# Attention in the mixing layers with unnormalised exponentials, their row sums inverted on 32 rows and widened by products, in a new order of steps

## The chip, the cores and the metric

One core of a Trainium2 chip runs the whole program. Times are device microseconds (us) from start to end of one execution. The engines are TensorE (PE), VectorE (DVE), ScalarE (ACT), GpSimd (POOL) and SyncE (SP, which issues the transfers). The metric is the median time of some runs.

## What is computed

The reference applies four layers to `x`, 32 sequences of 64 tokens with 256 channels (float32), with a context of the same shape. Layer 0 is a recurrent token mixer with 32 heads of 8 channels and a feed-forward part, layer 1 is cross-attention from `x` to the context with 16 heads of 16 channels, layer 2 is a small attention over channels, and layer 3 is two cross-attentions with 16 heads of 128 and an MLP. The change lies in layer 1:

```
scale = HEAD_DIM ** (-0.5)
a = _layer_norm(audio_kv, ln_gamma, ln_beta)
Q, K, V = hidden_states @ Wq.T, a @ Wk.T, a @ Wv.T      # each to (B, 16, 64, 16)
scores = jnp.einsum('bhtd,bhsd->bhts', Q, K) * scale
scores = jnp.where(mask, scores, -inf)
attn = jax.nn.softmax(scores, axis=-1)
out = jnp.einsum('bhts,bhsd->bhtd', attn, V)
out = out.transpose(0, 2, 1, 3).reshape(B, Tt, D) @ Wo.T
return hidden_states + jnp.tanh(gate) * out
```

## The kernel before, in words

The program has two blocks. `mixers` computes layers 0 to 2 (till 563 us), `attention_mlp` computes layer 3. The change touches `mixers` alone.

`mixers` takes 8 turns of 4 sequences each (256 tokens, two tiles of 128). The work of a turn is cut into five parts: **a** (layer 0 up to keys, values, receptance, decay and gate), **r** (the recurrence: for each of 8 dimensions TensorE spreads the values, VectorE multiplies and scans, GpSimd multiplies by the receptance), **s** (group norm, output, feed-forward, which ends in `x2`, layer 0's result), **b** (layer 1, which ends in `x3`) and **c** (layer 2, which ends in `x4`). For every engine each part is a generator of steps; `weave` takes the next step of a part for each letter of the strings in `TAKE`. So the order on an engine is a table written out by hand or by a program, and it interleaves five turns' parts: while layer 0 works on turn g+1, layer 1 is on turn g. No step is skipped or repeated. Between engines, semaphores named after steps (`PB.at(g, "heads")` and the like) say when a step's inputs are there. Two PSUM banks belong to each part: `B0` and `B1` to b, `R1` alone to s.

Layer 1 in a turn, with the lines of the profile:

- VectorE normalises the context's statistics (L952 to L957), ScalarE the tile; TensorE transposes it (L379) and `x2`, and makes keys, values and queries by `mm` (L373).
- Scores come in two halves of two row groups. For each half TensorE makes them (`ke`, `q1T`), VectorE scales and masks them (L1097), takes the maximum per row of 64 (L1102) and subtracts it (L1104); ScalarE takes the exponential (L891).
- VectorE then sums (L1109), inverts the 16 sums per partition (L1111) and multiplies the 1024 columns (L1113). TensorE transposes the result (L619, 8 of 128x128), ScalarE copies it (L895).
- TensorE multiplies with the values (`probs`, `v`), ScalarE copies the head outputs to `oT` (L898, the same memory as `x2T`), TensorE projects them (`wsq`, `x2T`), and VectorE adds them to `x2` with the gate (L1118), which gives `x3` and its statistics for part c.
- "mm" and "ml" are layer 2's two products of the context (`cn`, `w2l` and `w2l`, `cinb`); part c has two scores' steps (`mmT`, `mnT`), maxima (L1130), exponentials (L924, four instructions a half), a multiply on GpSimd (L1225), transposes (L686), `p`,`mlT` products and the sum (L1139).

```
yield f"softmax {i}"
ve.wait_ge(AB.sem, AB.at(g, f"exp {i}"))
ve.tensor_reduce(red[:, 1, rows[i]], p3[:, rows[i]], AX, ALU.add)
ve.drain()
ve.reciprocal(red[:, 2, rows[i]], red[:, 1, rows[i]])
ve.drain()
ve.tensor_tensor(p3[:, rows[i]], p3[:, rows[i]], over(red[:, 2, rows[i]]), ALU.mult)
```

Once, ahead of the turns, VectorE builds small matrices in `make_heads` (L969 to L977), and TensorE widens them ahead of turn 0's values (`widen_heads`).

Of the kernel before, what the change touches and what calls it, by code (L numbers as in the profile page):

```python
# [57 lines left out]
        "aaaaaaaaaaarrrarrarrarraarrasasaaasaarsrsraasbrsrsrarbbrbrbbabararaasaasabasrabsbbrbabsrbsrascrscrbb",  # L58
        "rbrarabcabrbaabrasaaascbasrcbsbrbcsbbrsabsrsrcarcrbbrbacrabarbrbsasbcaaaaabsabrscrbbcbabsrbscarsrscr",
        "brbbarabrcabrrbasbasaascasaacbrcbsabbrbbsbrsrcsrcarrbabrabcrbbarbarabacsaacsaabrscbrsbbbrsabbscrsrsr",  # L60
        "acrrbbarabcabbabrrbacascasabcabrsbbbsrbabrsrcscsrsrcbrbbrbrbrbcrbscsbscbsbbbsbbscsscbbbbbbcbccbcbbbb",
        "bcbccccc",
# [80 lines left out]
def mixers(nc, whole, alloc, sem, ps, k):  # L143
# [4 lines left out]
    with ExitStack() as stack:  # L148
# [4 lines left out]
        w2m = sb("w2m", [P, 2, E])  # L153
# [217 lines left out]
        def _(pe):  # L371
# [50 lines left out]
            def part_a(g):  # L422
# [62 lines left out]
                for m in HALVES:  # L485
                    last = mm(chan(A0)[:, m, :], dw2[:, m * P:(m + 1) * P], dl)
# [81 lines left out]
            def part_b(g):  # L568
# [1315 lines left out]
```

## Time and profile before

| | |
|---|---|
| median of 3 runs | 1618.05 us (1617.86 to 1618.66) |
| the profiled execution's own time | 1617.78 us |
| its span | 1616.0 us |
| PE busy | 1510.3 us (93%), 15633 instructions |
| DVE busy | 997.7 us (62%), 1702 instructions |
| ACT busy | 745.7 us (46%), 1355 instructions |
| POOL busy | 385.7 us (24%), 453 instructions |
| the mixers | 0 to 563.17 us |

The busy time of an engine is what its instructions took; register, semaphore and transfer-issuing instructions are not counted. A matmul's end is modelled, and matmuls overlap, so a mean duration of one times their count exceeds the busy time of the group. Idle time before an instruction is put down to the instruction that released it. "issue" is idle time in which the engine waited for nothing that the profile shows.

### The profile page before, as it was taken

The page shows a single profiled execution, that of the slowest core. Times are in us where ns is not written, and L with a number is a line of the kernel's source. Part 1 is how long each engine was busy: PE and PEld are TensorE (multiplying, and loading weights), DVE is VectorE, ACT ScalarE, POOL GpSimd, SP SyncE. Part 2 cuts the span into 40 slices and gives each one's busy share as a digit, 9 for nine tenths or more (in the row PEclk, how much of TensorE's full clock was granted, in tenths as well). Part 3 has the DMA queues.
Part 4 walks back from the last instruction along what each step waited for, and adds up shares of the span by engine and source line. Part 5 has one row for each costly group of instructions (what it writes and reads, how often), then busy time and mean ns, then how long its engine had stood idle before and what let it go on. Part 6 is the DMA issues. An engine that isn't in the chain of part 4 may idle for free.

```text
span 1616.0 us, 36339 instructions
## 1 busy us (share of the span) xinstructions
PE 1510.3 (93%) x15633; PEld 1283.8 (79%) x15633; DVE 997.7 (62%) x1702; ACT 745.7 (46%) x1355; POOL 385.7 (24%) x453
## 2 busy tenths in 40 slices
PE   7789999998977789999999999989999999999898
PEld 5466766766755678999999999879999999998797
DVE  4788989998895345555444444665544455455753
ACT  3446677678656433333333333543333333334522
POOL 3643553563441130220221122021022022130000
PEclk9899999999998999999999999999999999999999
DMA  7000000000001010100010000000000020000000
GB/s 195 8 8 15 1 15 15 2 14 8 8 1 50 2 66 2 34 15 20 34 35 1 34 34 30 6 34 2 34 34 34 2 86 34 2 1 2 1 27 27
DMA packets 26241, 39.25 MB, mean 24 GB/s; under 512 B 11777, under 2 KB 20833, under 8 KB 23521
## 3 DMA queue, kind: packets, MB, share of 16 engines
q1 hardware_dynamic: 26080, 36.94, 7.1%
q8 instruction: 123, 2.02, 0.5%
q14 instruction: 38, 0.30, 0.1%
HBM read 34.83 MB, written 2.10 MB: 23 GB/s over the span
## 4 chain that ended last, share of the span: by engine, by line
PE 59%; DVE 3%; ACT 1%; DVEq 1%; issue 0%
PE ps L1397 35%; PE ps L1438 11%; PE ps L1423 4%; PE ps L1506 4%; PE ps L1545 3%; PE ps L1412 2%; PE ps L1518 1%; DVE h_lo L1700 1%; PE ps L1405 1%; DVE xn L1691 1%; DVEq L1699 0%; DVE v L1736 0%; DVE xres L1719 0%; DVE st L1678 0%; DVE e L1750 0%
## 5 line engine op out<-in xcount | busy, mean ns | idle before, releaser
L1719 DVE TENSOR_TENSOR xres<-ps,xres 128x1024 f32<-128x1024 f32 x64 | 78.4, 1225 | 261.9 <-PE ps L1438 261.9
L1602 ACT ACTIVATE c_hi<-ps,hb 128x512 fp32r<-128x512 f32 x128 | 81.1, 685 | 268.2 <-PE ps L1423 268.2
L1369 POOL CAST w_hi<-early 128x512 fp32r<-128x512 f32 x60 | 34.5, 618 | 710.3 <-PE ps L1438 704.4
L1438 PE MATMUL ps<-w_hi,c_hi 128*128 128x256 f32 x512 | 144.5, 282 | 6.3 <-DVE c_lo L1710 6.3
L1397 PE MATMUL ps<-w_hi,ctx_hi 128*128 128x256 f32 x512 | 149.1, 291 | 1.3 <-ACT k3T L1620 1.3
L1736 DVE TENSOR_TENSOR v<-ps,vb 128x512 f32<-128x512 f32 x128 | 87.8, 690 | 94.5 <-PE ps L1397 94.5
L1438 PE MATMUL ps<-w_hi,c_lo 128*128 128x256 f32 x512 | 144.1, 281 | 0.0
L1397 PE MATMUL ps<-w_lo,ctx_hi 128*128 128x256 f32 x512 | 144.0, 281 | 0.0
L1438 PE MATMUL ps<-w_lo,c_hi 128*128 128x256 f32 x512 | 143.9, 281 | 0.0
L1397 PE MATMUL ps<-w_hi,ctx_lo 128*128 128x256 f32 x512 | 143.8, 281 | 0.0
L1208 POOL TENSOR_TENSOR work<-rT,work 128x512 f32<-128x512 f32 x64 | 85.0, 1330 | 168.9 <-DVE work L1030 150.8
L1710 DVE SCALAR_TENSOR_TENSOR c_lo<-ps,hb,c_hi 128x512 fp32r<-128x512 f32 x128 | 90.1, 745 | 53.5 <-ACT c_hi L1602 53.5
L1397 PE MATMUL ps<-h_hi,w_hi 128*128 128x512 f32 x256 | 108.5, 424 | 15.3 <-ACT qT L1613 7.6
L1620 ACT ACTIVATE k3T<-ps,hb 128x512 f32<-128x512 f32 x128 | 88.1, 689 | 54.3 <-PE ps L1397 54.3
L1613 ACT ACTIVATE qT<-ps,hb 128x512 f32<-128x512 f32 x128 | 87.9, 686 | 52.8 <-PE ps L1397 52.8
L1596 ACT COPY pT<-ps 128x512 f32<-128x512 f32 x64 | 37.7, 589 | 158.1 <-PE ps L1412 158.1
L1438 PEld LDWEIGHTS ps<-w_hi,c_hi 128*128 128x128 f32 x512 | 97.2, 190 | 9.5 <-DVE c_lo L1710 6.7
L1397 PE MATMUL ps<-ctx_hi,w_hi 128*128 128x512 f32 x256 | 101.9, 398 | 0.0
L1397 PE MATMUL ps<-h_lo,w_hi 128*128 128x512 f32 x256 | 101.6, 397 | 0.0
L1397 PE MATMUL ps<-ctx_lo,w_hi 128*128 128x512 f32 x256 | 101.6, 397 | 0.0
L1397 PE MATMUL ps<-ctx_hi,w_lo 128*128 128x512 f32 x256 | 101.3, 396 | 0.0
L1397 PE MATMUL ps<-h_hi,w_lo 128*128 128x512 f32 x256 | 101.1, 395 | 0.0
(270 smaller groups left out, 3908.7 us busy)
## 6 DMA issues: line engine op xcount, KB each, us to landing
early<-in_w SPq DMA_DIRECT2D x16, 1024.0 KB, 4.9
early<-in_vrows SPq DMA_DIRECT2D x16, 256.0 KB, 5.2
cin<-in_ctx SPq DMA_DIRECT2D x8, 256.0 KB, 3.2
cinb<-in_ctx SPq DMA_DIRECT2D x8, 256.0 KB, 2.7
xn<-in_fc SPq DMA_DIRECT2D x2, 1024.0 KB, 9.5
out<-xres SPq DMA_DIRECT2D x4, 512.0 KB, 2.9
xres<-in_x SPq DMA_DIRECT2D x1, 1792.0 KB, 9.8
wsq<-in_sq SPq DMA_DIRECT2D x1, 1280.0 KB, 7.4
```

Of the source, the lines that this page charges most:

```text
L1208: gp.tensor_tensor(pr[:, d % Q], rT[:], sc[:, d % 2], ALU.mult).then_inc(GR.sem, GR.one(f"read {d}"))
L1397: last = pe.matmul(out, a, b, start=n == 0, stop=n == len(every) - 1)
L1423: last = pe.matmul(ps[w * L:(w + 1) * L, BC + half, (hd * GJ + n) * L:(hd * GJ + n + 1) * L], v[rows, g % 2, n, at:at + L], pT[rows, hd, n ...
L1438: last = pe.matmul(ps[:, BO + t // 2, (t % 2) * E:(t % 2 + 1) * E], a[:, hd, at:at + P], b[:, pp, WO + hd * E:WO + (hd + 1) * E], start=hd ...
L1506: done = pe.matmul(ps[h * L:(h + 1) * L, BS + hd, t * SW:t * SW + L + 1], qT[:, hd, (2 * t + h) * L:(2 * t + h + 1) * L], kT[:, hd, place, :],
L1545: last = pe.matmul(ps[:, bank + t // 2, (t % 2) * E:(t % 2 + 1) * E], a[:, m % 2, t * P:(t + 1) * P], b[:, f, :], start=f == 0 and o == 0 ...
L1602: act.activation(c_hi[:, hd].rearrange("p (a x) -> p a x", a=2), ps[:, BC:BC + 2, hd * GT // 2:(hd + 1) * GT // 2], ACT.Identity, bias=hb[ ...
L1613: act.activation(qT[:, hd], ps[:, BA, :], ACT.Identity, bias=hb[:, pp, 0, hd:hd + 1])\
L1620: act.activation(kT[:, hd, :, 0:L], ps[:, BB, :].rearrange("p (b l) -> p b l", b=GB), ACT.Identity, bias=hb[:, pp, 1, hd:hd + 1]).then_inc ...
L1710: last = ve.scalar_tensor_tensor(c_lo[:, hd].rearrange("p (a x) -> p a x", a=2), ps[:, BC:BC + 2, hd * GT // 2:(hd + 1) * GT // 2], hb[:, ...
L1719: ve.tensor_tensor(xres[:, tiles(g), :], ps[:, BO:BO + 2, :].rearrange("p a (b x) -> p (a b) x", x=E), xres[:, tiles(g), :], ALU.add).then ...
L1736: ve.tensor_tensor(v[:, g % 2, 2 * half:2 * half + 2], ps[:, (BB, BA)[half], :].rearrange("p (t x) -> p t x", t=2), vb[:, pp:pp + 1, :].br ...
```

## The change

The multiply of the probabilities with the inverted sums goes. The exponentials are transposed and multiplied with the values as they are. The sums of both halves (32 per partition: 4 row groups x 2 channel halves x 4 sequences) are transposed by one product with the identity to 32 rows (partitions 64 to 95 of bank `B1`) x 128 columns; VectorE takes their reciprocal from there to the same partitions of `inverse`; four products with 0/1 matrices `to_heads` widen each head's inverse to its 16 channels in `B1`, in the layout of `oT`; and VectorE multiplies `oT` by them in place. `to_heads` lies in unused partitions of `dw2` and `w2m`, made once by four copies in `make_heads`. `probsT` waits for the sums as well, "out" for VectorE's product "o", "mm" for ScalarE's `oT`. The four strings of `TAKE` are new, with 16 more letters each for TensorE and VectorE.

```diff
@@ mixers @@
-        dw2 = sb("dw2", [DLORA, E])
+        dw2 = sb("dw2", [P, E])
...
+        SR = slice(L, L + 32)
+        to_heads = [dw2[SR, q * P:(q + 1) * P] for q in range(2)] + [w2m[SR, 1, q * P:(q + 1) * P] for q in range(2)]
...
-        red = sb("red", [P, 3, ROWS])
+        red = sb("red", [P, 2, ROWS])
+        inverse = sb("inverse", [P, P])
@@ tensor, part_b @@
                 for i in range(2):
                     yield f"turn {i}"
-                    pe.wait_ge(VB.sem, VB.at(g, f"probs {i}"))
-                    if i == 1:
+                    pe.wait_ge(AB.sem, AB.at(g, f"exp {i}"))
+                    if i == 0:
+                        pe.wait_ge(VB.sem, VB.at(g, "in 1"))
+                    else:
                         pe.wait_ge(AB.sem, AB.at(g, "probsT 0"))
...
                 last.then_inc(PB.sem, PB.one("heads"))
+                yield "sums"
+                pe.wait_ge(VB.sem, VB.at(g, "sums 1"))
+                mm(ps[SR, B1, 0:P], red[:, 1, :], eye[:]).then_inc(PB.sem, PB.one("sums"))
+                yield "wide"
+                pe.wait_ge(VB.sem, VB.at(g, "inverse"))
+                for q in range(NQ):
+                    last = mm(ps[:, B1, q * P:(q + 1) * P], to_heads[q], inverse[SR, :])
+                last.then_inc(PB.sem, PB.one("wide"))
                 yield "out"
-                pe.wait_ge(AB.sem, AB.at(g, "oT"))
+                pe.wait_ge(VB.sem, VB.at(g, "o"))
                 to_tokens(B1, W["aWo"], oT).then_inc(PB.sem, PB.one("out"))
                 yield "mm"
+                pe.wait_ge(AB.sem, AB.at(g, "oT"))
@@ scalar, part_b @@
                     act.wait_ge(PB.sem, PB.at(g, f"probs {i}"))
+                    act.wait_ge(VB.sem, VB.at(g, f"sums {i}"))
@@ vector, make_heads @@
+                for q in range(NQ):
+                    ve.tensor_copy(to_heads[q].rearrange("p (r e d) -> p r e d", r=4, e=2),
+                                   eye[SR, L:L + 32].rearrange("p (r q e) -> p q r e", q=NQ, e=2)[:, q].unsqueeze(3)
+                                   .broadcast_to([32, 4, 2, D1]))
@@ vector, part_b @@
-                    yield f"softmax {i}"
+                    yield f"sums {i}"
                     ve.wait_ge(AB.sem, AB.at(g, f"exp {i}"))
-                    ve.tensor_reduce(red[:, 1, rows[i]], p3[:, rows[i]], AX, ALU.add)
-                    ve.drain()
-                    ve.reciprocal(red[:, 2, rows[i]], red[:, 1, rows[i]])
-                    ve.drain()
-                    ve.tensor_tensor(p3[:, rows[i]], p3[:, rows[i]], over(red[:, 2, rows[i]]), ALU.mult)\
-                        .then_inc(VB.sem, VB.one(f"probs {i}"))
+                    if later(g):
+                        ve.wait_ge(PB.sem, PB.at(g - 1, "sums"))
+                    ve.tensor_reduce(red[:, 1, rows[i]], p3[:, rows[i]], AX, ALU.add).then_inc(VB.sem, VB.one(f"sums {i}"))
+                yield "inverse"
+                ve.wait_ge(PB.sem, PB.at(g, "sums"))
+                ve.reciprocal(inverse[SR, :], ps[SR, B1, 0:P]).then_inc(VB.sem, VB.one("inverse"))
+                yield "o"
+                ve.wait_ge(PB.sem, PB.at(g, "wide"))
+                ve.wait_ge(AB.sem, AB.at(g, "oT"))
+                ve.tensor_tensor(oT[:], oT[:], chan(B1), ALU.mult).then_inc(VB.sem, VB.one("o"))
```

TensorE in the last turn of layer 1, before, from its second transpose of `x2` to its output (L373 is `mm`; `ke,q1T` are its scores, `mmT,mnT`, `eye,p` and `p,mlT` belong to layer 2):

```order
L379 MATMUL ps<-eye,x 128x128 x4
L373 MATMUL ps<-aT,wsq 128x256 x4
L373 MATMUL ps<-wsq,aT 64x128 x16
L373 MATMUL ps<-x2T,wsq 128x256 x4
L373 MATMUL ps<-ke,q1T 64x128 x16
L373 MATMUL ps<-mmT,mnT 128x256 x4
L373 MATMUL ps<-ke,q1T 64x128 x16
L686 MATMUL ps<-eye,p 128x128 x16
L619 MATMUL ps<-eye,probs 128x128 x8
L373 MATMUL ps<-p,mlT 64x256 x8
L619 MATMUL ps<-eye,probs 128x128 x8
L373 MATMUL ps<-probs,v 32x64 x32
```

The same stretch in the changed kernel, from the second scores of layer 2 on (its `mm` is L378, and the last row is the output; `eye,red` are the sums, `inverse,dw` and `inverse,w2m` the widening):

```order
L378 MATMUL ps<-x2T,wsq 128x256 x4
L702 MATMUL ps<-eye,p 128x128 x8
L378 MATMUL ps<-ke,q1T 64x128 x16
L702 MATMUL ps<-eye,p 128x128 x8
L378 MATMUL ps<-ke,q1T 64x128 x16
L378 MATMUL ps<-p,mlT 64x256 x8
L626 MATMUL ps<-eye,probs 128x128 x16
L378 MATMUL ps<-probs,v 32x64 x32
L378 MATMUL ps<-eye,red 32x128
L378 MATMUL ps<-inverse,dw 128x128 x2
L378 MATMUL ps<-inverse,w2m 128x128 x2
L378 MATMUL ps<-wsq,x2T 128x256 x4
```

Layer 2's scores (`mmT,mnT`) have moved from between the two scores of layer 1 to before the transpose of `x2`; its last product (`p,mlT`) from between the two transposes to before both; the sums and the widening stand between heads and output.

VectorE in the last turn, from the last scores' subtraction to layer 1's addition, before:

```order
L1104 TENSOR_TENSOR probs<-probs,red 128x1024
L1136 RECIPROCAL red<-red 128x4
L1109 TENSOR_REDUCE red<-probs 128x16
L1111 RECIPROCAL red<-red 128x16
L1113 TENSOR_TENSOR probs<-probs,red 128x1024
L1109 TENSOR_REDUCE red<-probs 128x16
L1111 RECIPROCAL red<-red 128x16
L1113 TENSOR_TENSOR probs<-probs,red 128x1024
L1139 SCALAR_TENSOR_TENSOR xres<-ps,blo,x 128x512
L1143 BN_STATS stx<-xres 128x6 x2
L1146 BN_AGGR mvx<-stx 128x2 x2
L1148 COPY xres_mv<-mvx 128x4
```

and in the changed kernel:

```order
L1125 TENSOR_TENSOR probs<-probs,red 128x1024
L1132 TENSOR_REDUCE red<-probs 128x16 x2
L1164 SCALAR_TENSOR_TENSOR xres<-ps,blo,x 128x512
L1168 BN_STATS stx<-xres 128x6 x2
L1171 BN_AGGR mvx<-stx 128x2 x2
L1173 COPY xres_mv<-mvx 128x4
L1135 RECIPROCAL inverse<-ps 32x128
L1139 TENSOR_TENSOR x2T<-x2T,ps 128x512
L1143 SCALAR_TENSOR_TENSOR x<-ps,tg,x 128x512
```

The two small reciprocals and the two multiplies of 1024 columns are gone, the addition of layer 2's previous turn stands behind the sums, and one reciprocal on 32 partitions and one product of 512 columns have come in ahead of layer 1's addition.

## Rows read from the trace of the kernel before

**Rows 1.** Busy time by stretches: us, each engine's busy us (instructions), PEclk, DMA share, GB/s

```profile
117.94:471.38 353.44, 327.43 (x2700) 242.82 (x2698) 318.87 (x594) 248.28 (x518) 170.68 (x172) 1.00 0.03 9
471.38:503.90 32.52, 24.50 (x200) 18.03 (x196) 21.94 (x49) 22.00 (x40) 3.83 (x3) 0.95 0.18 61
503.90:563.17 59.27, 43.38 (x404) 35.63 (x400) 24.83 (x42) 29.00 (x62) 7.58 (x4) 0.88 0.01 1
563.17:1616.00 1052.83, 1023.73 (x11784) 922.65 (x11784) 552.99 (x868) 393.57 (x632) 148.85 (x208) 0.99 0.07 24
```

**Rows 2.** Waits in the six turns (117.94 to 471.38): us in total, times, longest

```profile
DVE work L1030 <- issue: 6.8, 38, 0.5
DVE early L999 <- PE ps L373: 2.9, 4, 1.0
...
PE ps L373 <- DVE tail L962: 6.4, 6, 2.3
PE ps L379 <- ACT xn L718: 3.3, 5, 1.0
```

**Rows 3.** Groups of VectorE in the six turns: busy us, mean ns, idle before

```profile
L1113 DVE TENSOR_TENSOR probs<-probs,red 128x1024 f32<-128x1024 f32 x12 | 18.0, 1498 | 0.9
L1037 DVE TENSOR_TENSOR bon<-ps,vT 128x512 f32<-128x512 f32 x6 | 4.1, 677 | 0.3 <-PE ps L373 0.3
L1049 DVE RECIPROCAL gsd<-gsd 128x64 f32<-128x64 f32 x6 | 3.3, 543 | 0.0
L1111 DVE RECIPROCAL red<-red 128x16 f32<-128x16 f32 x12 | 3.0, 253 | 0.9
```

**Rows 4.** Groups of TensorE in the six turns, and one row of its timeline

```profile
L373 PE MATMUL ps<-ke,q1T 32*64 32x128 f32 x384 | 13.2, 274 | 0.0
L373 PE MATMUL ps<-w2l,cinb 128*128 128x128 f32 x48 | 6.7, 282 | 1.6 <-DVE shift L957 1.6
...
347.19 1.99 PE L373 MATMUL ps<-x2T,wsq 128*128 128x256 f32 x8
```

**Rows 5.** A group of ScalarE in the six turns: table loads, mean ns

```profile
L849 ACT ACT_TABLE_LOAD x6 | 7.7, 1283 | 0.1
```

**Rows 6.** Timeline of VectorE in the last turn: start, us, instruction, idle before

```profile
516.88 1.23 DVE L1104 TENSOR_TENSOR probs<-probs,red 128x1024 f32<-128x1024 f32 x1
520.11 1.29 DVE L1097 SCALAR_TENSOR_TENSOR probs<-ps,mbias 128x512 f32<-128x512 f32 x2 [0.63 <-PE ps L373]
522.79 1.23 DVE L1104 TENSOR_TENSOR probs<-probs,red 128x1024 f32<-128x1024 f32 x1
537.92 0.75 DVE L1118 SCALAR_TENSOR_TENSOR x<-ps,tg,x 128x512 f32<-128x512 f32 x1 [3.85 <-PE ps L373]
```

**Rows 7.** Timeline of TensorE and ScalarE in the last turn

```profile
516.20 1.93 PE L373 MATMUL ps<-mmT,mnT 64*128 64x256 f32 x8 [2.05 <-ACT p L924]
521.51 1.97 PE L686 MATMUL ps<-eye,p 128*128 128x128 f32 x8 [1.47 <-POOL p L1225]
529.74 2.14 PE L373 MATMUL ps<-p,mlT 128*64 128x256 f32 x16
531.80 1.09 PE L619 MATMUL ps<-eye,probs 128*128 128x128 f32 x8
534.09 1.10 PE L373 MATMUL ps<-probs,v 128*32 128x64 f32 x64 [1.20 <-ACT probs L895]
535.89 1.99 PE L373 MATMUL ps<-wsq,x2T 128*128 128x256 f32 x8 [0.69 <-ACT x2T L898]
...
524.05 1.06 ACT L891 ACTIVATE probs<-probs 128x1024 f32<-128x1024 f32 x1 [2.68 <-DVE probs L1104]
532.93 1.01 ACT L895 COPY probs<-ps 128x1024 f32<-128x1024 f32 x1 [2.08 <-PE ps L619]
```

**Rows 8.** Timeline of the start: VectorE's copies, TensorE's use of them

```profile
24.68 3.22 DVE L974 COPY heads<-blk 128x16 f32<-128x16 f32 x4
...
29.01 0.64 PE L373 MATMUL ps<-eye,heads 128*32 128x128 f32 x16
```

More of the change, by code:

```diff
@@ L57 @@
     "tensor": [
[L58 to L62, printed above, removed]
+        "aaaaaaaaaaarrarrarrrarraararasaasaasarsarrsasrbsrsarbrbrarbabrrabsabsaaabsaarsbarbbbbsrabsabrsrbsrca",
@@ L63 @@
+        "carrbbrbbarcrbabscbsaaacsbcasbarbbrbabbsbrbsracrasrsbcbrrabacrabrbarbsaasbaasaacbrsbrcbbbcrbasbabsbr",
+        "srscrcarabbrbbrcbarrbsaasbaabcasarbsbbrbcrbcsbabsbrasrcscrbrabbrbarcarbarbsaabsacasaabscrbrcbbbsarbs",
+        "bsbrbscraacrrabbrabbrcarbrasbaasbaabascrbscrbbbcrbsabbsbrscrcsrrcbbrbrbbrbrcsbscbbsbbbsbcbsbbcscsscb",
+        "bbbbcbcbcbbbbbbbbcbccccc",
     ],
     "scalar": [
-        "aaaaaaasaaaaaaaaaabsssasaaaaabsssassaabbbsaabbabassabsasabaaabbssasbbcascbsscbaababcbbbacbassabsascb",
@@ L74 @@
-        "rsbrrarrcaarcaarccrabrsbbbbbscrrsrbssrcrrssrbrbcrrsrrrcarrcrrrbbcsbbbsbscssbscsbbscbbccbbcbbcbcccccc",
+        "aaaaaaaabrrrrrrrarrrararrbrarrraarasaassrrrsrsarassrrrrarrsarrrrrraarsaababsbbbsrbrsrarsbrabsasrbrrr",
+        "crasrbrbrracrarrracsacabbcbsbbscbrsrrrbrbsaabascrrsrbrrbrrsacrrraaraarcrascbcbsbbbsbararsarrsbcbrsbr",
+        "srrcrrbasbrrcrarrrarcacrscababsbbbbsrrrsrbsrbcsbrcrsrarabrbasrrracrrrraarcasaccbabsbbbsbrsrrsrcbssbr",
+        "arbarcrasrrbabrrrcrraarrccrasacabbsbbbbsrrrsrbscbrsbrcsrrrrbcsbrrrrcrrcrcrbsbbbbsbasbsbscbcssbcbsccc",
@@ L75 @@
+        "bbbbbbcbbbcccccc",
     ],
     "gpsimd": [
-        "aaaaaarrarrrrrrrrrrrrrraaaarbraaarrrrrrrrrrrrarraaaarraarrrbrrrrrrrrrraraaraaracacrrrrrrrrrrrrrarbca",
-        "arraaaacrrrrrrrrrrbrrrraaaaaacacrrrrrrrbrrrrrarraarrcaacaarrrrrrrrbrrrrraararrccraaraarrrbrrrrrrrrrc",
-        "rrcbcccc",
+        "aaabararaarrrrrrrrrrrrrraaarraaaarrrrrrrrrrrrrraaaaaarrarrrrrrrbrrrrrrraracaaracaarrrrrrrrrraarrrrab",
+        "arcaaarcrrrrrrrrrrarrrrabaaracaacrrrrrrrbrrrrrrrraaaaraccaarrrrrrrrrrrrarrrbaracaraaacrrrrrrrbrrrrrr",
@@ L80 @@
+        "rcccbccc",
     ],
@@ L296, in mixers @@
         GR = Steps(sem("gpsimd_r_steps"), ["first 0"] + [x for d in D for x in ([f"first {d + 1}"] if d + 1 < S else []) + [f"read {d}"]])
-        PB = Steps(sem("tensor_b_steps"), ["a", "x2", "k", "v", "q", "scores 0", "scores 1", "probs 0", "probs 1", "heads", "out", "mm", "ml"])
+        PB = Steps(sem("tensor_b_steps"), ["a", "x2", "k", "v", "q", "scores 0", "scores 1", "probs 0", "probs 1", "heads", "sums", "wide", "out", "mm", "ml"])
         AB = Steps(sem("scalar_b_steps"), ["sd", "cn", "aT", "x2T", "ke", "v1", "q", "exp 0", "exp 1", "probsT 0", "probsT 1", "oT", "mmT", "mlT"])
-        VB = Steps(sem("vector_b_steps"), ["mv", "rs", "in 0", "less 0", "in 1", "less 1", "probs 0", "probs 1", "x3"])
+        VB = Steps(sem("vector_b_steps"), ["mv", "rs", "in 0", "less 0", "in 1", "less 1", "sums 0", "sums 1", "inverse", "o", "x3"])
         GB_ = Steps(sem("gpsimd_b_steps"), ["mask"])
@@ L485, in part_a @@
                 for m in HALVES:
-                    last = mm(chan(A0)[:, m, :], dw2[:, m * P:(m + 1) * P], dl)
+                    last = mm(chan(A0)[:, m, :], dw2[0:DLORA, m * P:(m + 1) * P], dl)
                 last.then_inc(PA.sem, PA.one("decay out"))
```

13 lines of the change are left out of this document (6 added, 7 removed).

## The prediction

> **What bounds the kernel now.** I read the busy time by stretches first, since the change touches only the mixing layers, which end at 563.17 us; after that no instruction changes [rows 1]. The rows are to show three regimes: six full turns (between the attention sums of turns 1 and 7, 353.44 us, 58.9 per turn), then the last turn of the first mixer alone, then 59.27 us in which only the last turns of attention and of the third layer are left. In the six turns TensorE is busy 327.43 us (92.6%) and VectorE 318.87 (90.2%); ScalarE has 248.28 (70%) and GpSimd 170.68. In the last stretch no engine passes 75%: there a chain of handovers counts, not an engine's load.
>
> Then who waits for whom in the six turns. VectorE is idle 34.6 us, but of that only 14.6 is waiting for another engine (13 entries, the largest in [rows 2]); the rest is its own, 7.2 put down to issue and some 13 of gaps of about 0.08 us at drains. So its own load is 353.4 - 14.6 = 338.8, **56.5 per turn, with 2.4 of waiting**. TensorE's 26.0 us idle is all waiting for others: **54.6 per turn, with 4.3 of waiting**. The nearer bound is VectorE, by 1.9 us per turn, and TensorE stands close behind it. This closeness is the case: the change takes from the one and gives to the other.
>
> **VectorE, per turn.** Gone are two multiplies of the probabilities and two 16-wide reciprocals: 2 x 1.498 + 2 x 0.253 = 3.50 us, with the gaps at two drains each, 0.075 x 4 = 0.3, so 3.8 [rows 3]. (The multiply's mean of 1.498 stands against 1.23 of subtractions of the same size in [rows 6], where GpSimd has little to do.) The two sums stay. New is a reciprocal on 32 partitions x 128 elements. Reciprocals of 16 and 64 elements took 253 and 543 ns, 6.0 ns per element, so 128 take 0.93. New is also a 512-wide product of the head outputs with widened inverses read from PSUM; the like of it took 0.68 [rows 3]. Together 1.6. **Net -2.2 per turn.** The bounds of the reciprocal are 0.54 (its 64-wide row) and 1.09 (twice that), so -2.6 to -2.0. The Trainium skill, "VectorE: DVE Perf Modes", section on two Vector instructions with no wait between them, says that an instruction whose operands start in another quadrant than those before is held until they have finished. The new reciprocal starts at partition 64, and would cost about 0.1 to 0.2 more by that page's rule, as an estimate; no row of before has such a pair.
>
> **TensorE, per turn.** New are one product for the sums and four that widen the inverses, each with 128 moving columns and two instructions in the trace. Products of 128 columns with all rows took 6.7 us for 24, 0.28 each; those with 32 rows, spread over the row groups, 13.2 us for 192, 0.07 each [rows 4]. The four new ones all read partitions 64 to 95, so I take 0.28: **+1.4 per turn** (+0.34 were they concurrent). The Trainium skill, "TensorE: Matmul & The Clock Gate", Part 3 on packing small matmuls, gives the same choice as a rule: only tiles in distinct row groups run side by side, and a single one with 32 rows takes as long as with 128.
>
> **The six turns.** Loads go from 56.5 and 54.6 to 54.3 and 56.0: the bound changes hands, and the larger falls by 0.5. With 2.4 of waiting over the larger one the period falls by 0.5; with the two engines' waits keeping their sum of 6.7 it is (54.3 + 56.0 + 6.7)/2 = 58.5, less by 0.4. I take -0.45 x 6 = **-2.7 us**. ScalarE's order holds 72 table loads for 70 before; two at 1.283 us [rows 5] lie in an engine that is idle 30% of the time, and cost up to 2.6 if both come ahead of a copy that TensorE awaits. New waits: the copies of the transposed probabilities wait for the sums too; the third "out" waits for VectorE's product, and with it "mm", "ml" and, on TensorE's queue, the first mixer's steps put behind them. In the middle turns the new order puts a spread or the first mixer's "out" between sums and widening, which covers it. GpSimd and SP issue what they did.
>
> **The last turn, where the handovers count.** I walk turn 7 of attention. Before [rows 6, 7]:
> (i) VectorE has the second scores' input at 520.11, since TensorE waited 2.05 us for exponentials of the third layer and did its product first. In the new order that product and its maximum come ahead of the turn, and only transposes (1.97 at most) stand before the second scores. The earlier subtraction ends at 518.11, so the input goes there: -2.0.
> (ii) From the last subtraction's start at 522.79, which ends at 524.02, to the end of the second copy of transposed probabilities at 532.93 + 1.01 = 533.94 are 9.9 us: sum, inverse, multiply twice, the third layer's product on TensorE (2.14) and the transposes. After: exponential 1.06, during which the first transposes run; first sum ends at 1.2 behind the subtraction, copy 1.0, second transposes 1.1, copy 1.0, with handovers 4.5. That is -5.4. The third layer's product now stands ahead of both transposes and is done earlier.
> (iii) From the heads' products (534.09) to the layer's addition (537.92) were 3.8 us. After: heads 1.10, sums 0.28, inverse 0.93, widening 1.13, product 0.68, output 1.99, six handovers of some 0.07: 6.5. That is +2.7. The copy of the heads runs beside sums and inverse.
> Together -4.7. TensorE's rows of 1.97 for eight transposes, against 1.09 later, are at a lower clock (mean 0.88 in this stretch, [rows 1]); two further groups at the slow rate would cost 1.7, so the step lies between -6 and -2.5. Behind it, the 25.25 us to the end of the mixers are the same chain. In the stretch before (471.38 to 503.90) VectorE has 3.5 us less to do, but the first mixer's last turn goes through handovers on three engines, and the third layer's steps come ahead of its first feed-forward product: 0.
>
> **The start.** Four copies build the widening matrices behind four like them, which took 3.22 us while GpSimd was at work to 27.7 [rows 8]. TensorE takes the head matrices at 29.01, when its product ends; they were ready at 28.4. Four copies of 0.25 bring them to 29.4: **+0.4**. At the old pace of 0.8 each it were +2.6; no gain is possible, as nothing is removed here. Weights and masks are loaded as before.
>
> **Sum.** 1617.78 (the profiled execution's own time, span 1616.0) - 2.7 - 4.7 + 0.4 = **1610.8 us**. The median of the runs shown is 0.3 above the profiled one, so I leave it at that. A measurement of this kernel can tell about 0.2% (3.2 us) from no change; the forecast is 0.43%.
>
> **Rivals.**
> *VectorE alone sets the pace.* Then the whole -2.2 per turn comes back: -13.2 - 4.7 + 0.4, **1600.3**. For it: TensorE waits 6.4 us in total for one VectorE product (L962) [rows 2], and its own waits of 4.3 per turn can swallow 1.4. Against: eight instructions of 256 columns took 1.99 us with the next following at once [rows 4], which leaves no hidden room in busy time. The Trainium skill, "Perfetto Trace Analysis", section on identifying the most-contended engine, holds matmul busy time a bad measure of distance to the roofline and asks for weight-load time; that is 242.82 of 353.44 here, 69%, which would leave TensorE room and speaks for this rival. 0.15.
> *TensorE becomes the bound.* If its waits of 4.3 per turn come from the order of the first mixer's chain (normalise, transpose, mix, feed-forward, all through one PSUM bank) and not from VectorE's load, they stay, and the period becomes TensorE's load plus 4.3: +1.4 x 6 = +8.4, - 4.7 + 0.4, **1621.9**: slower. It decides from the point where TensorE's waits stay above some 4 us per turn. For it: of its waits some are for ScalarE (3.3 for the normalised tile alone). Against: the largest is for VectorE. 0.17.
> *No net change.* The six turns give nothing and the last turn half its gain, or two table loads are exposed: 1617.8 + 0.4 - 2.4, about **1616**. For it: the new order has other steps ahead of others on all four engines, and a few tenths per turn are all that the six turns are said to give. Against: the last turn's gain rests on work taken out of a chain that nothing else covers [rows 6, 7]. 0.20.
> *Forecast:* 0.48, its own range 1606 to 1614.5.
>
> **How the numbers follow.** Faster by over 0.2%: forecast and first rival, 0.63. Within: 0.20. Slower: 0.17. The range takes in all four cases but their far ends: 1600 to 1622.
>
> **What would show it.** Right: in six full turns VectorE's busy time falls by about 13 us and TensorE's rises by about 8.4; the period falls by 0.3 to 0.6; VectorE waits more than before (about 4.2 per turn) and TensorE less (2.5); the new reciprocal takes 0.9 us, the widening's eight instructions 1.1; from the last subtraction to the layer's addition in turn 7 there are about 11 to 12 us, where there were 15.1. Wrong: TensorE's waits stay and the period is 60 us (second rival), or the period falls by 2 us (first); a widening product that waits for VectorE with the mixer's steps queued behind it; a last turn in which the second scores still wait for the third layer; head matrices that hold TensorE at 29 us.

## The result, and the profile after

The changed kernel takes **1628.99 us** in the median (1627.45 to 1632.01, 4 runs), the kernel before 1617.95 us beside it (1616.51 to 1618.66, 4 runs): ratio **1.007**, interval 1.0055 to 1.0085. It is slower by 0.7%, where the prediction had 0.4% faster. The profiled execution took 1628.58 us, with a span of 1626.8 us.

The busy time by stretches answers to [rows 1]. The first stretch is the start, up to turn 1's attention sum; it was 117.94 us long before, with a granted clock of 0.93.

```profile
0.00:127.75 127.75, 98.40 (x479) 66.52 (x481) 68.34 (x146) 48.96 (x101) 52.16 (x65) 0.81 0.26 66
```

```profile
127.75:480.27 352.52, 334.62 (x2799) 249.83 (x2798) 313.87 (x588) 253.81 (x523) 171.05 (x175) 1.00 0.03 9
480.27:517.02 36.75, 29.12 (x253) 22.41 (x251) 24.66 (x50) 25.46 (x50) 1.01 (x1) 0.91 0.16 55
517.02:575.75 58.73, 43.80 (x406) 36.23 (x402) 21.99 (x39) 25.59 (x54) 9.51 (x6) 0.88 0.00 1
575.75:1626.80 1051.05, 1021.12 (x11784) 920.04 (x11784) 555.20 (x868) 393.43 (x632) 149.16 (x208) 0.99 0.07 24
```

So nearly the whole loss of 10.8 us lies where I had +0.4: the start took 9.8 us more. The six turns gained 0.9, the last turn of the first mixer lost 4.2, the rest gained 0.5 and 1.8. The stretches don't hold quite the same work: the start has 76 TensorE instructions fewer than before (479 for 555), 64 of them scores of layer 1, which the new order puts behind A1.

The same marks serve for all kernels below. A is the attention sum (the line that adds the bonus; A0 is turn 0's), x3 and x4 are the sums that end layers 1 and 2, and x2 is VectorE's multiplication right ahead of the sum that ends layer 0 (0.8 us before the mark of the stretches above); times are read from VectorE's timeline, in us.

Each row is one profiled execution, and executions differ. The version with more TensorE work has, up to 143.7 us, the very instructions of the version with the mask late, and yet reaches A1 at 112.6 us where that one takes 119.6. So differences of a few us in the first two columns, between single rows, show nothing by themselves.

| kernel | start to A0 | A0 to A1 | A1 to A7 | A7 to x2 | x2 to x3 | x3 to x4 |
|---|---|---|---|---|---|---|
| before | 62.8 | 55.1 | 353.4 | 31.8 | 34.8 | 22.8 |
| after | 76.3 | 51.4 | 352.5 | 36.0 | 34.2 | 22.8 |
| mask late | 68.3 | 51.2 | 352.3 | 36.0 | 34.2 | 22.8 |
| before, mask early | 73.7 | 56.2 | 357.6 | 32.2 | 34.8 | 23.6 |
| mask sent first | 66.9 | 48.9 | 353.1 | 36.8 | 34.0 | 23.7 |
| before's order | 62.3 | 54.8 | 386.4 | 39.7 | 39.9 | 22.8 |
| new order, old softmax | 69.3 | 51.4 | 386.6 | 39.0 | 34.3 | 22.8 |
| more TensorE | 64.2 | 48.4 | 358.5 | 35.0 | 34.3 | 25.0 |
| more VectorE | 64.1 | 48.4 | 367.3 | 35.9 | 34.1 | 23.6 |
| before, more TensorE | 64.7 | 60.3 | 358.2 | 33.0 | 34.8 | 23.8 |
| before, more VectorE | 63.2 | 54.8 | 363.2 | 33.6 | 35.9 | 22.8 |
| idle products at the end | 69.3 | 51.2 | 352.4 | 35.5 | 29.7 | 22.8 |
| idle products, start and end | 64.6 | 48.5 | 352.4 | 33.9 | 29.7 | 23.7 |
| before, idle products | 63.4 | 56.2 | 358.5 | 31.7 | 32.5 | 22.8 |

**The start.** GpSimd's timeline, before and after (start, us, instruction, idle before and its releaser). Before, the five mixes of turn 0 ran as one group at 22.00:

```profile
22.00 5.72 POOL L1175 TENSOR_TENSOR early<-early,xs 128x512 f32<-128x512 f32 x5
27.67 0.33 POOL L1183 COPY kv<-s 128x8 f32<-128x8 f32 x2
```

In the changed kernel:

```profile
21.84 2.31 POOL L1200 TENSOR_TENSOR early<-early,xs 128x512 f32<-128x512 f32 x2
33.00 1.08 POOL L1241 TENSOR_SCALAR mbias<-masku 128x256 f32<-128x256 uint8 x1 [8.85 <-DMA masku<-in_mask]
34.23 0.86 POOL L1243 TENSOR_SCALAR mbias<-mbias 128x256 f32<-128x256 f32 x1 [0.15 <-issue]
35.17 1.18 POOL L1200 TENSOR_TENSOR early<-early,xs 128x512 f32<-128x512 f32 x1
```

The new order has layer 1's mask step between the second and the third mix of turn 0. The mask's transfer stands far back in SyncE's queue; GpSimd stands still for 8.85 us, and three mixes that were ready stand behind it. TensorE's values product comes 6 us late, then ScalarE's copies and VectorE's first step of the recurrence (TensorE, ScalarE and VectorE of the changed kernel; before, `rT` was copied at 34.01):

```profile
36.45 6.26 PE L378 MATMUL ps<-early,wsq 128*128 128x256 f32 x16 [6.10 <-issue]
```

```profile
42.74 0.58 ACT L812 COPY rT<-ps 128x512 f32<-128x512 f32 x1 [1.43 <-PE ps L378]
```

```profile
43.36 0.88 DVE L1035 SCALAR_TENSOR_TENSOR zr<-rT,col,kT 128x256 f32<-128x256 f32 x2 [12.12 <-ACT rT L812]
```

After this stand TensorE's granted clock is below its full level for long (a share of 0.50 is the lower level, 1.2 for 2.4 GHz). Stretches 45 to 60 and 60 to 80 us after (before: 0.77 and 1.00):

```profile
45.00:60.00 15.00, 9.27 (x43) 5.45 (x43) 13.54 (x24) 5.13 (x12) 9.43 (x10) 0.73 0.06 18
60.00:80.00 20.00, 18.00 (x58) 9.07 (x56) 11.77 (x23) 4.39 (x9) 12.21 (x16) 0.50 0.00 2
```

**The six turns.** Groups of VectorE, to set beside [rows 3] (before, the subtraction L1104 took 1458 ns and the gating L1056 482 ns):

```profile
L1125 DVE TENSOR_TENSOR probs<-probs,red 128x1024 f32<-128x1024 f32 x12 | 19.3, 1611 | 0.9
L1077 DVE SCALAR_TENSOR_TENSOR att<-att,col,gT 128x256 f32<-128x256 f32 x12 | 6.8, 610 | 0.5
L1135 DVE RECIPROCAL inverse<-ps 32x128 f32<-32x128 f32 x6 | 5.7, 955 | 0.2
L1139 DVE TENSOR_TENSOR x2T<-x2T,ps 128x512 f32<-128x512 f32 x6 | 4.1, 687 | 0.1
L1058 DVE TENSOR_TENSOR bon<-ps,vT 128x512 f32<-128x512 f32 x6 | 4.1, 681 | 3.3 <-PE ps L378 3.2
```

And of TensorE, beside [rows 4]:

```profile
L378 PE MATMUL ps<-inverse,dw 32*128 32x128 f32 x24 | 4.2, 296 | 2.0 <-DVE inverse L1135 2.0
L378 PE MATMUL ps<-inverse,w2m 32*128 32x128 f32 x24 | 3.6, 270 | 0.0
L378 PE MATMUL ps<-eye,red 128*32 128x128 f32 x12 | 2.3, 277 | 0.0
```

Who waits for whom in these turns, beside [rows 2]:

```profile
DVE early L1020 <- PE ps L378: 4.9, 9, 1.0
DVE kv L1041 <- PE ps L378: 3.6, 4, 2.0
DVE bon L1058 <- PE ps L378: 3.2, 2, 1.7
PE ps L378 <- DVE tail L979: 2.8, 3, 1.8
```

The new instructions cost what was foreseen. VectorE is busy 5.0 us less. The 13.2 of the prediction held 1.8 us of gaps at drains, which are not busy time, so 11.4 is the number to compare. The groups that went and came make 11.2 of it. Against that the subtraction and the gating run 1.8 and 1.5 us longer in all, and the stretch holds four more pieces each of two groups (2.5 and 2.0 us), since the order is another. VectorE waits more for other engines (21.3 us for 14.6), TensorE less (17.6 for 25.2). The directions are right, the sum is small.

The longer subtractions have a cause that the timelines show. A subtraction that no two-operand instruction of GpSimd (TENSOR_TENSOR, such as its mixes) overlaps takes 1.23 us; overlapped ones take up to 2.26 us before and 3.01 after. Before, 5 of the 16 are overlapped by more than 0.3 us, in the changed kernel 8, and in the old algorithm with the new order (experiment 5) 9. So this too comes with the new order, GpSimd's among it, and not with the new softmax. The gating's extra 1.5 us is one instruction of 2.02 us (the others 0.48), under such an instruction as well.

**The last turn of layer 1.** VectorE, to set beside [rows 6]:

```profile
527.29 1.29 DVE L1118 SCALAR_TENSOR_TENSOR probs<-ps,mbias 128x512 f32<-128x512 f32 x2 [5.43 <-PE ps L378]
533.79 1.22 DVE L1125 TENSOR_TENSOR probs<-probs,red 128x1024 f32<-128x1024 f32 x1
542.91 0.95 DVE L1135 RECIPROCAL inverse<-ps 32x128 f32<-32x128 f32 x1 [3.49 <-PE ps L378]
546.03 0.69 DVE L1139 TENSOR_TENSOR x2T<-x2T,ps 128x512 f32<-128x512 f32 x1 [2.16 <-PE ps L378]
550.50 0.75 DVE L1143 SCALAR_TENSOR_TENSOR x<-ps,tg,x 128x512 f32<-128x512 f32 x1 [3.78 <-PE ps L378]
```

And TensorE, beside [rows 7]:

```profile
532.55 1.06 PE L626 MATMUL ps<-eye,probs 128*128 128x128 f32 x8 [0.78 <-DVE probs L1118]
537.39 1.94 PE L626 MATMUL ps<-eye,probs 128*128 128x128 f32 x8 [3.78 <-ACT probs L912]
540.52 1.93 PE L378 MATMUL ps<-probs,v 128*32 128x64 f32 x64 [1.19 <-ACT probs L912]
542.24 0.64 PE L378 MATMUL ps<-eye,red 128*32 128x128 f32 x2
543.92 1.21 PE L378 MATMUL ps<-inverse,dw 32*128 32x128 f32 x4 [1.05 <-DVE inverse L1135]
544.93 1.06 PE L378 MATMUL ps<-inverse,w2m 32*128 32x128 f32 x4
546.77 3.69 PE L378 MATMUL ps<-wsq,x2T 128*128 128x256 f32 x8 [0.78 <-DVE x2T L1139]
```

From the last subtraction to layer 1's sum there are 16.7 us; 15.1 before, 11 to 12 predicted. TensorE stands idle for 3.78 us ahead of the second transposes, and most of what stands behind takes nearly twice its time: heads 1.93 (1.10 in [rows 7]), output 3.69 (1.99).

### The profile page after: what moved, and what is told of

The parts are those of the page before. It is cut to its first block, busy times and chain, and to the rows that moved or that the text cites. A ratio compares the mean times of both kernels' runs of the same rounds, so it can differ in the third digit from the quotient of the medians.

```text
span 1626.8 us, 36503 instructions
## 1 busy us (share of the span) xinstructions
PE 1527.1 (94%) x15713; PEld 1295.0 (80%) x15713; DVE 984.1 (60%) x1690; ACT 747.3 (46%) x1357; POOL 382.9 (24%) x453
## 4 chain that ended last, share of the span: by engine, by line
PE 59%; DVE 3%; ACT 1%; DVEq 1%; issue 0%
PE ps L1422 34%; PE ps L1463 11%; PE ps L1448 4%; PE ps L1531 4%; PE ps L1570 3%; PE ps L1437 2%; DVE h_lo L1725 1%; PE ps L1543 1%; PE ps L1430 1%; DVE xn L1716 0%; DVEq L1724 0%; DVE v L1761 0%; DVE xres L1744 0%; DVE st L1703 0%; DVE e L1775 0%
## 5 line engine op out<-in xcount | busy, mean ns | idle before, releaser
L1394 POOL CAST w_hi<-early 128x512 fp32r<-128x512 f32 x60 | 34.3, 616 | 709.0 <-PE ps L1463 703.5
```

## The experiments

The kernel before ran at a median of 1619 to 1623 us beside the others, so ratios are compared, not medians. The stretches of a run come from its one profiled execution.

**1. The mask step behind the mixes** (GpSimd's string alone):

```diff
-        "aaabararaarrrrrrrrrrrrrraaarraaaa...
+        "aaaararaarrrrrrrrrrrrrraaarbraaaa...
```

> The changed kernel with one letter moved: GpSimd's mask step of turn 0 goes back behind the first step of the recurrence of turn 1, where the kernel before has it. Theory A (the mask step waits for its transfer, which lands at 33 us, and holds three mixing steps and with them TensorE's value product by 8.8 us, after which TensorE's clock is low until 78 us): the first attention sum of the mixer goes from 76.3 us back to 62 to 65 us and the whole from 1629.0 to about 1615 to 1618. Rival B (the new algorithm costs the time in the full turns and in the last one, the start would be caught up later): the first sum moves, but the whole stays within 4 us of 1629.

Measured 1617.07 us (1613.78 to 1623.19, 12 runs), ratio 0.9979 (0.9963 to 0.9996). Start to A0 falls from 76.3 to 68.3 us (62 to 65 expected) and no other stretch moves by more than 0.2. In the two later profiles with the mask late and added work (experiments 6 and 7) A0 comes at 64.2 and 64.1. One letter in GpSimd's string is worth 0.9% by the two ratios, 0.6 to 1.2% by the ends of their intervals. Rival B, that the whole would stay at 1629, is out.

**2. The kernel before, with its mask step early** (`aaaaaarr...b` to `aaabaaarr...`).

> The kernel before with the same one letter moved the other way: the mask step of turn 0 directly behind GpSimd's second mixing step. Theory A: slower by 9 to 14 us, 1627 to 1632, with a first sum of the mixer at 72 to 77 us instead of 62.8. Rival B: less than 4 us, since later turns have slack to catch up.

Measured 1630.86 us (1624.17 to 1635.91, 10 runs), ratio 1.0051 (1.0032 to 1.0069). The same letter makes the old algorithm slower as well, as expected: 10.9 us more to A0. In this profile turn 1 also ran at a lower clock (0.91 for 0.97), which is 4 us of the A1 to A7 column. So this fault is in GpSimd's order, not in the softmax.

**3. The mask sent first.** GpSimd's order is the changed kernel's, SyncE's is not:

```diff
@@ sync @@
+            load_mask(0)
             constants(lora_in, (w1m[:], k["maa_w1"]), ...
```

> The changed kernel with its own orders on all engines, GpSimd's mask step ahead of the mixes of turn 0 included; SyncE alone sends turn 0's two mask transfers earlier, ahead of the mixing weights, where they stood behind the second half of x. Theory (GpSimd stands before a transfer that hasn't landed, and not the step's own time costs): the mask step no longer waits 8.9 us, the mixes behind it start before 27 us, the first attention sum is read at 66 to 70 us (76.3 in the changed kernel, 68.3 with the mask late), and the time is 1616 to 1621 us, as with the mask step put behind the mixes. Rival (the place of the step itself, 1 to 2 us of GpSimd and the mixes' order, costs): the sum stays above 73 us and the time above 1625.

Measured 1620.73 us (1615.66 to 1622.88, 12 runs), ratio 0.998 (0.9962 to 0.9999). The step stands where it stood, and no longer waits (GpSimd's timeline):

```profile
26.18 1.13 POOL L1246 TENSOR_SCALAR mbias<-masku 128x256 f32<-128x256 uint8 x1
```

A0 comes at 66.9 us. It was the wait for the transfer, not the step. The next mix starts at 28.40 us, where before 27 was expected: all of this engine's start is 1.9 us later than in the changed kernel (its first cast stands at 20.46 for 18.53), in a kernel that differs only by the two transfers sent ahead of the weights.

**4. The new algorithm in the old order**, sums right behind the heads, widening right ahead of the output.

> The new algorithm in the order of the kernel before: only the new letters are added (sums right behind the heads' products, widening right before the output, inverse three steps and the product right before the layer's addition). Theory A+C (algorithm near neutral in the full turns, its chain from sums to output loses in the last turn what the softmax gains): 1618 to 1626. Rival B (the algorithm itself is the loss): 1626 or more. If the loads of VectorE set the pace, and a good order is not needed for it: below 1612.

Measured 1663.55 us (1662.55 to 1672.96, 5 runs), ratio 1.0271 (1.0241 to 1.0302): far above the 1618 to 1626 that I expected. Its rival, that the algorithm itself is the loss, fits this number but not experiment 1, where the same algorithm is no slower than before.

**5. The old algorithm in the new order**, mask late.

> The old algorithm in the new order (letters of the new steps left out, mask step of turn 0 late as in the first kernel of this call). Theory A: with the mask late the new order is no worse than the old one by itself, 1614 to 1624. Rival D (the new order is bad in itself, mostly in the last turns of mixer and attention): over 1626.

Measured 1656.95 us (1651.89 to 1659.02, 5 runs), ratio 1.0203 (1.0176 to 1.023); 1614 to 1624 was expected. Each half of the change alone costs 33 us in the six turns, with the one placement of the steps that was tried. It is waiting and clock together. In the old order TensorE is idle for 40.6 us of the six turns and busy 345.8, at a granted clock of 0.95; with the old softmax in the new order idle 47.3 and busy 339.3, at 0.96. Before it is idle 26.0 and busy 327.4, in the changed kernel idle 17.9 and busy 334.6, both at 1.00. Where the waiting goes can be read from the waits of 120 to 500 us, first of the new algorithm in the old order, then of the old one in the new:

```profile
DVE x L1143 <- PE ps L378: 23.0, 6, 3.9
PE ps L378 <- DVE x2T L1139: 17.2, 6, 4.2
```

```profile
PE ps L619 <- DVE probs L1113: 23.4, 8, 7.3
```

In the old order VectorE waits for the output in every turn (3.8 us), and TensorE for VectorE's product "o" (2.9 us): the longer chain heads, sums, inverse, widening, "o", output isn't covered by other parts. In the new order TensorE comes to the transposes before VectorE has multiplied.

**6. to 9. Which engine bounds?** Work that changes nothing, about +1.9 us a turn on TensorE ("mm" three times) or +2.0 us on VectorE (two reciprocals of 32x128), in the version with the mask late and in the kernel before:

```diff
@@ tensor, "mm" @@
-                for j in range(MJ):
+                for j in (0, 1, 0, 1, 0, 1):
@@ vector, part_b, "in" (once a turn; into a buffer of its own in the kernel before) @@
+                for _ in range(2):
+                    ve.drain()
+                    ve.reciprocal(inverse[0:32, :], eps[0:32].broadcast_to([32, P]))
```

> The changed kernel with the late mask step, and in every turn the step mm makes its two products of 256 columns three times instead of once: 1.9 us more on TensorE per turn, no new wait. If TensorE is now the bound of the full turns (my prediction: the bound changes hands), the six turns take 9 to 13 us more than the 352.3 of the kernel without it. If VectorE still is: 0 to 4 us more. If neither alone (both full, handovers between): 4 to 9.

> The changed kernel with the late mask step, and in every turn two reciprocals of 32 x 128 elements more on VectorE ahead of the context's statistics: 2.0 us more per turn with two drains, nobody waits for them. If TensorE is now the bound: the six turns take 0 to 5 us more. If VectorE still is: 9 to 13 us.

> The kernel before with the same products three times in mm, 1.9 us more on TensorE per turn. If VectorE was its bound, as I read it (56.5 of load per turn against 54.6): the six turns take 0 to 6 us more than 353.4. If TensorE was: 9 to 13.

> The kernel before with the same two reciprocals more on VectorE, 2.0 us per turn. If VectorE was its bound: the six turns take 9 to 13 us more than 353.4. If TensorE was, or neither alone: 0 to 6.

| kernel | ratio (interval) | added in six turns, as priced | A1 to A7 grew by |
|---|---|---|---|
| mask late, more TensorE | 1.002 (1.0001 to 1.004) | 11.4 us TensorE | 6.2 us |
| mask late, more VectorE | 1.0069 (1.0046 to 1.0092) | 12.1 us VectorE | 15.0 us |
| before, more TensorE | 1.0037 (1.0017 to 1.0057) | 11.4 us TensorE | 4.8 us |
| before, more VectorE | 1.0086 (1.0062 to 1.0109) | 12.1 us VectorE | 9.8 us |

A microsecond on TensorE costs 0.42 before and 0.54 after, one on VectorE 0.81 and 1.24 (quotients of the last two columns). Of the four expectations, those for the kernel before came true. In the changed kernel more TensorE gave 6.2 us, in the class "neither alone" (4 to 9), and more VectorE gave 15.0, above the 9 to 13 for VectorE as the bound.

A slope above 1 asks for another cause than load, and the profile has one: with more VectorE work the same 2799 TensorE instructions were busy for 340.3 us instead of 334.6, at a granted clock of 0.98 for 1.00 (before: 331.2 for 327.4, also at 0.98). With these 5.7 and 3.8 us taken off, as an estimate, VectorE's slopes are 0.77 after and 0.50 before. They are still above TensorE's, but by little before. So VectorE is the nearer bound in both kernels, by one execution each. The bound doesn't change hands, though TensorE is busy 95% of the time and VectorE 89%; TensorE has come nearer to being one.

**10. Idle products in the last turns** of the version with the mask late: products of 128 columns that nobody reads, where TensorE stood idle.

```diff
@@ tensor, part_b @@
                 for i in range(2):
                     yield f"turn {i}"
+                    if ends and i == 1:
+                        idle(A0, 14)
...
+                if last_turn:
+                    idle(A0, 4)
```

> The changed kernel with the mask late (1617.1 us), and in its last turns products of 128 columns whose result nobody reads: 14 ahead of the second transposes of the probabilities in turns 6 and 7, and in turn 7 also 4 ahead of the heads' products, 3 ahead of the widening, 2 ahead of the output. Theory (the last turns lose to the clock): TensorE stands idle 3.78 us ahead of those transposes, and then makes heads, sums, widening and output at half the granted clock; with the gap filled they run at the full one, heads 1.1 us for 1.93, widening 0.6 to 1.1 for 2.2, output 1.99 for 3.69. Turn 7 from the attention sum to x2 falls from 36.0 to about 33.5 us, and from x2 to x3 from 34.2 to about 29.6; in all 5 to 7 us less, some 1611 us. Rival (the chain is made of handovers, and the clock is no matter): within 2 us of 1617, the two stages at 35 to 36 and 33 to 34.5 us.

Measured 1613.04 us (1608.87 to 1619.05, 6 runs), ratio 0.9929 (0.9903 to 0.9955). x2 to x3 falls from 34.2 to 29.7 us, as foreseen; A7 to x2 only to 35.5, where 33.5 was expected. That the clock is the cause in x2 to x3 can be read off: the second transposes start 3.6 us behind the last subtraction with and without the idle products, and what stands behind them (second transposes, heads, sums, two widenings, output) takes 10.5 us of TensorE in the changed kernel and 5.8 here.

**11. Idle products at the start too**, `idle(C0, 5)` ahead of turn 0's spreads 3 to 7.

> The version with products that nobody reads in the last turns, and five more ahead of each of turn 0's spreads 3 to 7, where TensorE has gaps of 0.8 to 1.9 us and its clock falls to half from 45 to 73 us in the version with the mask late. Theory (the start loses to the clock too): the granted clock of 50 to 75 us rises above 0.8, the stretch from the start to turn 1's attention sum falls from 119.5 to about 113 us, as in the two runs where the clock rose earlier, and the time is about 4 to 6 us below that of the version with products in the last turns alone. Rival (the start is set by VectorE's and GpSimd's steps of the recurrence): the two stretches together stay above 117 us, and the time is within 2 us of the other version.

Measured **1609.62 us** (1606.58 to 1611.08, 6 runs), ratio **0.9909** (0.9885 to 0.9934): the fastest of all, 3.4 us below experiment 10 (4 to 6 expected). Its slowest run lies below the fastest of the kernel before anywhere (1615.7). The kernel before ran slower beside experiments 3, 10 and 11 (1623.25) than beside the others (1619.1 to 1619.4); against those the same median would be 0.6% less, so the gain is 0.6 to 0.9%. The clock holds (45 to 60 and 60 to 80 us; with the mask late alone it was 0.61 and 0.65), and A1 comes at 113.16 us for 119.56:

```profile
45.00:60.00 15.00, 10.10 (x71) 7.11 (x73) 12.40 (x25) 6.92 (x17) 7.23 (x9) 1.00 0.05 17
60.00:80.00 20.00, 19.25 (x113) 13.45 (x110) 11.36 (x24) 9.14 (x18) 13.47 (x16) 1.00 0.00 1
```

The 6.4 us to A1 are not shown to come from the idle products. The version with more TensorE work has none there, and in its profile the clock came back by itself in the second of these stretches, with A1 at 112.58:

```profile
45.00:60.00 15.00, 11.06 (x42) 5.24 (x42) 11.62 (x23) 7.01 (x17) 8.19 (x10) 0.57 0.01 2
60.00:80.00 20.00, 19.20 (x110) 13.31 (x108) 11.54 (x25) 9.66 (x19) 12.25 (x15) 1.00 0.00 0
```

What the runs do show is that every one of the six has a mean granted clock of 0.988 to 0.991 over the whole kernel, where those of experiment 10 have 0.981 to 0.987, and that they spread over 4.5 us for 10.2.

The last turn of layer 1 in this version, VectorE and TensorE:

```profile
516.91 1.23 DVE L1137 TENSOR_TENSOR probs<-probs,red 128x1024 f32<-128x1024 f32 x1
524.12 0.95 DVE L1147 RECIPROCAL inverse<-ps 32x128 f32<-32x128 f32 x1 [1.57 <-PE ps L378]
526.32 0.69 DVE L1151 TENSOR_TENSOR x2T<-x2T,ps 128x512 f32<-128x512 f32 x1 [1.25 <-PE ps L378]
529.09 0.75 DVE L1155 SCALAR_TENSOR_TENSOR x<-ps,tg,x 128x512 f32<-128x512 f32 x1 [2.09 <-PE ps L378]
```

```profile
516.56 3.29 PE L378 MATMUL ps<-eye 128*128 128x128 f32 x28
520.51 1.06 PE L632 MATMUL ps<-eye,probs 128*128 128x128 f32 x8 [0.66 <-ACT probs L924]
522.77 1.10 PE L378 MATMUL ps<-probs,v 128*32 128x64 f32 x64 [0.30 <-ACT probs L924]
527.06 1.99 PE L378 MATMUL ps<-wsq,x2T 128*128 128x256 f32 x8
```

From subtraction to sum 12.2 us, and from heads to sum 6.3: the prediction's 11 to 12 and 6.5. The 14 products (28 instructions) fill the gap, and the clock stays.

**12. The kernel before with idle products** at the start and in its own gaps of the last turn.

> The kernel before, with the same idle products at the start (five ahead of each of turn 0's spreads 3 to 7) and, at its own gaps in the last turn of layer 1 (idle times of 2.05, 1.47 and 2.67 us), 10 ahead of layer 2's second scores and 8 and 14 ahead of its transposes. Theory (the version with the change and idle products owes its 0.991 in part to idle products as such): the start gains 3 to 5 us here too (117.9 to about 113 to 115), the last turn 2 to 4, and the ratio to the kernel before is 0.995 to 0.997; what the change itself brings is the rest, 0.4 to 0.6%. Rival (only the changed kernel's order has gaps worth filling): within 0.1% of the kernel before.

Measured 1620.51 us (1615.32 to 1622.96, 12 runs), ratio 0.9992 (0.9975 to 1.0008): no difference, the rival's number. Expected were 0.995 to 0.997. x2 to x3 gains 2.3 us, but the start gains nothing (A1 at 119.53 for 117.94), and in this profile turn 1 ran at 0.91 (as in experiment 2), which takes back 4:

```profile
119.53:183.11 63.58, 59.93 (x443) 43.94 (x442) 52.77 (x96) 37.50 (x85) 28.35 (x33) 0.91 0.03 10
```

So the gain of experiment 11 wasn't to be had by idle products in these places of the kernel before alone; it took the changed softmax and its order too. The change without them is worth 0.2% (experiment 1), of which the interval leaves 0.0 to 0.4.

## Why the prediction was wrong

Step by step, against its own sum of 1610.8 us. It had -7.0 us, and the profiled execution shows +10.8.

- **The start, +0.4: wrong, and this turned the sign.** The failed sentence is "GpSimd and SP issue what they did". They issue the same instructions, but GpSimd in another order, and I had set only TensorE's and VectorE's rows beside each other. I had asked of VectorE, TensorE and ScalarE what stands behind a waiting instruction, and of GpSimd not. Experiments 1 to 3 show the cause from three sides: without the misplaced step 8.0 us less to A0 and 0.9% by the ratios; with it in the kernel before 10.9 us more and 0.5%; and with the transfer sent earlier 9.4 us less. The 1.6 us of the start that the mask late leaves are less than two executions of the same instructions differ by, and nothing is shown of them. The feared part, head matrices that hold TensorE, didn't come: the copies were done at 25.7 us here, where GpSimd stood still. With the mask late, where GpSimd was adding, the four new ones took 1.7 us, half of the old pace that I had feared, and were done at 28.4; TensorE took the head matrices at 29.95, straight from the product before, without a wait.
- **The last turn, -4.7: -0.6 (34.8 to 34.2 us), the mechanism right, the size not.** (i) held: 6.5 us from the first scores' input (527.29) to the last subtraction (533.79) for 8.6, -2.1. (ii), from the last subtraction's start to the second copy's end, was 6.6 us for 5.7, (iii), from heads to sum, 10.0 for 6.5. Both are the clock: the named "two further groups at the slow rate" were six, because taking VectorE's work out of the chain leaves TensorE without work while ScalarE does the exponential and then the copy (which also waits for VectorE's first sum, done at about 536.1, just as the exponential). Filled, the stretch x2 to x3 is 5.1 us shorter than before (34.8 to 29.7), near the -4.7 of the sum, but with work that the change did not have.
- **The stretch ahead of it, 0: wrong by +4.2.** TensorE is busy 29.1 us in it for 24.5, with 253 instructions for 200, at 0.91 for 0.95: the new order puts more of layers 1 and 2 in here. By count these are 32 instructions of layer 1's scores, 13 of layer 2 and 8 of the widening: part of what the start no longer holds. So this loss and the 3.7 us that A0 to A1 gained are in part the same work in another place. In the versions of experiments 10 and 11 the stretch is 0.5 and 2.1 us shorter, though they have the same instructions here; the rest was not taken apart.
- **The six turns, -2.7: -0.9, and for a partly wrong reason.** The new work was priced right (reciprocal 955 ns for 0.93 us, product 687 ns for 0.68, TensorE +7.2 us for +8.4). But other instructions of VectorE grew longer by some 3 us under GpSimd's two-operand instructions, so its load fell by less, and the bound didn't pass to TensorE (experiments 6 to 9). An estimate from the slopes: at those of the kernel before, VectorE's 5.0 us less is worth 4.1 and TensorE's 7.2 more costs 3.0, together -1.1; at those of the changed one 6.2 and 3.9, together -2.3. The measured -0.9 lies at the near end. Experiments 4 and 5 show the limit of such sums: they hold only where the order covers the waits, and a wrong one is worth 33 us here.
- **The range and the rivals.** None of the rivals was this one. The nearest by its time, TensorE as the bound (1621.9), has the wrong mechanism: TensorE's waits fell as forecast. The measured 1629.0 lies outside all four cases. Without the misplaced mask the change gives 0.9979, in my case "faster" but only just, with an interval (0.9963 to 0.9996) that takes in "no net change" as well. Experiment 11's 1609.6 us stands beside the forecast's 1610.8 by luck: idle products are in it that I hadn't thought of, and its parts differ from mine (by its profile, start -4.8 for +0.4, six turns -1.0 for -2.7, A7 to x2 +2.1 for 0, x2 to x3 -5.1 for -4.7).

## What to carry to other kernels

When a change lays the orders out anew, compare every engine's order row by row, the idle engine's too, and ask of each moved step which transfer it needs and where that stands in the queue: an engine 24% busy cost more here than the two busy ones gave. When work is taken out of a chain of handovers, look at what TensorE does in the gap that is left; if nothing, its clock can fall and take the gain. Here fourteen products that nobody reads, and nine more behind them, brought it back (in the kernel before such products changed the time by nothing that could be told). And try an algorithm in the order that suits it: old order with new algorithm would have condemned the change at +2.7%. Last, before a few us in the start of one profile are given a cause, look for another run with the same instructions there: here two such runs lay 7 us apart.

## What the runs showed of the hardware

- TensorE's clock can stay at its lower level while the engine is busy again: in the changed kernel 60 to 80 us show 0.50, though it was busy 18 of those 20 us; ahead of them it had stood for 6.1 us, and worked 9.3 of the 15 us from 45 to 60. That long stand isn't needed for it: with the mask late, without such a stand, the two stretches show 0.61 and 0.65. With five idle products ahead of each of five spreads they show 1.00 and 1.00. And the same instructions can get another clock in another execution: with more TensorE work (the same up to 143.7 us) they show 0.57 and 1.00. Turn 1 of the kernel before took 59.3 us at a clock of 0.97, and 63.6 at 0.91 in the profile of experiment 12, which has the same instructions in that turn.
- VectorE's small copies depend on its neighbour: the four copies into `heads` took 3.22 us while GpSimd was adding ([rows 8]) and 0.42 us while GpSimd stood waiting, and the four new ones 0.7 us (below). With the mask late, where GpSimd was adding again, they took 2.95 and 1.7. The subtractions of 128x1024 show the same: 1.23 us in each of the 14 kernels when no TENSOR_TENSOR of GpSimd overlapped them, and up to 3.02 us when one did.

```profile
24.62 0.42 DVE L991 COPY heads<-blk 128x16 f32<-128x16 f32 x4
25.06 0.35 DVE L994 COPY dw<-eye 32x128 f32<-32x128 f32 x2
```

- An engine's busy share doesn't say what a microsecond on it costs: TensorE at 95% cost 0.54 us per us added, VectorE at 89% cost 1.24 (0.77 without TensorE's slower clock, as estimated above). By the rule of the Trainium skill that the prediction cited ("Perfetto Trace Analysis", identifying the most-contended engine), TensorE's matmul busy time is a poor measure of how near it is to its limit. The slopes agree with it as to which engine is nearer; the period of the rival that was built on it (2.2 us less per turn) did not come, it was 0.15.
